# A GRU scan feeding a mixture of experts: gates in the order r, n, z, and another form of the new state

## The chip, the cores and the metric

The kernel runs on one NeuronCore of a Trainium2 chip. TensorE (PE) multiplies matrices and writes to PSUM, VectorE (DVE) and ScalarE (ACT) do the element-wise work, GpSimd (POOL) and SyncE (SP) issue DMAs here. The engines run side by side and wait for each other by semaphores. The metric is the device time of one execution in microseconds (us), lower is better.

## The reference

`x` has 8 sequences of 256 tokens with 512 features. A GRU runs over the 256 tokens; its states go through a mixture of 8 experts (two for each token) and a shared expert, and the result is added to `x`. The change touches the GRU alone:

```python
def cell(h, x):
    gi = x @ W_ih + b_ih
    gh = h @ W_hh + b_hh
    i_r, i_z, i_n = jnp.split(gi, 3, axis=-1)
    h_r, h_z, h_n = jnp.split(gh, 3, axis=-1)
    r = jax.nn.sigmoid(i_r + h_r)
    z = jax.nn.sigmoid(i_z + h_z)
    n = jnp.tanh(i_n + r * h_n)
    h_new = (1.0 - z) * n + z * h
    return (h_new, h_new)
```

Each state needs the one before it, so the 256 steps run one after the other.

## The kernel before, in words

**One step** goes round four engines. `recur` on PE multiplies the state by W_hh: 16 matmuls with the low half of the weights (L709, released by `g_hi`, the high half of the new state) and 16 with the high half (L715, which also need `g_lo`, its low half). They add up in one PSUM bank, `psG`, with 128 columns for each gate in the order r, z, n. The last one raises `step_mm`.

`step` on DVE then turns the gates round: L1061 transposes the 128 columns of r into `Tt`, L1063 the 256 columns of z and n. ACT's `place` (L1453) has already put the input's share of r and z beside them (`placed`), and n's place holds its bias. L1065 sums r, L1067 sums z and n. ACT takes tanh of r (L1467) and of z (L1469); a sigmoid is half of a tanh plus one half. L1070 makes (tanh r + 1) × n, L1072 halves it and adds the input's share, and ACT takes tanh n (L1471). Meanwhile DVE makes zc from tanh z (L1075) and zh = (tanh z + 1) × old state (L1077). L1080 multiplies zc by n; L1084 adds half of zh and writes the high half of the new state, which releases PE. L1086 writes the whole state `Hs`, L1089 the low half, and ACT copies both away (`keep`, L1483).

**Around the step** a planner places everything else (gate inputs of later tokens, conversion of weights, experts, the shared expert): each piece has an engine, a cost and a due step, and follows that step's gate work on its engine, in program order. DVE's planned work stands behind L1089 and ahead of the next L1061; PE's behind `recur`. Where PE has less than 1.2 us of planned work, `warm` (L870) issues filler matmuls into `psG`, once the gates have been transposed: `int((1.7 - load) / 0.165)` of them, ten where there is no planned work. The next `recur` follows them.

**Waits.** `e.wait_ge` puts a wait ahead of the next instruction of an engine; some instructions have two or three. Those that matter here:

```python
e.wait_ge(th_r, t + 1)
e.wait_ge(red_zn, t + 1)
...
e.wait_ge(g_m, t + 1)
e.wait_ge(g_zh, t + 1)
need(e, kept, t - 1)
```

The first two stand ahead of L1070, the other three ahead of L1084.

Of the kernel before, what the change touches and what calls it, by code (L numbers as in the profile page):

```python
# [7 lines left out]
ALU = mybir.AluOpType  # L8
# [316 lines left out]
def adaln_ffn(nc, x, xt, h0, wih, whh, bih, bhh, wr, wgu, wd, ident, const16, small, ids, rowinit, hpad, y):  # L325
    with ExitStack() as ctx:
# [68 lines left out]
        Hs, zh, qq, zc = [view(take(128), 32, F32) for _ in range(4)]  # L395
# [87 lines left out]
        def col(k):  # L483
# [42 lines left out]
        step_mm, tr_r, tr_zn, red_r, red_zn, g_q, g_w, g_zc, g_zh, g_m, g_H, g_hi, g_lo = (  # L526
            sem(s) for s in ("step_mm", "tr_r", "tr_zn", "red_r", "red_zn", "g_q", "g_w", "g_zc", "g_zh", "g_m",
                             "g_H", "g_hi", "g_lo"))
# [137 lines left out]
        def _(e):  # L666
# [200 lines left out]
            def warm(t, n):  # L867
                e.wait_ge(tr_zn, t + 1)
                for _ in range(n):
                    e.matmul(psG[:, 0:384], trih, whv[0][0][:, :, :, 0:32], start=True, stop=True)  # L870
# [50 lines left out]
        def _(e):  # L921
# [102 lines left out]
            e.tensor_tensor(hst[1][:, :, 0], c3(Hs), hst[1][:, :, 2], ALU.subtract).then_inc(h_start, 1)  # L1024
            link(e.tensor_scalar(bh, bh, col(C_SH), None, ALU.mult))
# [3 lines left out]
            e.tensor_copy(Tt[:, 8:12, 32:40], bh[:, 8:12].rearrange("p (c o) -> p c o", o=1)  # L1029
# [25 lines left out]
            def step(t):  # L1055
                gt = gi[t // SUB % 2][:, :, (t % SUB) * B:(t % SUB) * B + B]
                new = hst[t % 2]
                e.wait_ge(step_mm, t + 1)
                if t == 0:
                    e.wait_ge(h_start, 2)  # L1060
                e.transpose(Tt[:, 0:4, 0:32], psG[:, 0:128].rearrange("p (f m) -> p f m", m=32)).then_inc(tr_r, 1)  # L1061
                e.wait_ge(placed, t + 1)
                e.transpose(Tt[:, 4:12, 0:32], psG[:, 128:384].rearrange("p (f m) -> p f m", m=32)).then_inc(tr_zn, 1)  # L1063
                e.wait_ge(tr_r, t + 1)
                e.tensor_reduce(U3[:, 0:4], Tin[:, 0:4, 0:B], AX.X, ALU.add).then_inc(red_r, 1)  # L1065
                e.wait_ge(tr_zn, t + 1)
                e.tensor_reduce(U3[:, 4:12], Tin[:, 4:12, 0:B], AX.X, ALU.add).then_inc(red_zn, 1)  # L1067
                e.wait_ge(th_r, t + 1)
                e.wait_ge(red_zn, t + 1)
                e.scalar_tensor_tensor(out=qq, in0=Ur, scalar=1.0, in1=Un, op0=ALU.add, op1=ALU.mult).then_inc(g_q, 1)  # L1070
                e.wait_ge(g_q, t + 1)
                e.scalar_tensor_tensor(out=c3(qq), in0=c3(qq), scalar=0.5, in1=gt[:, 8:12, :],  # L1072
                                       op0=ALU.mult, op1=ALU.add).then_inc(g_w, 1)
                e.wait_ge(th_z, t + 1)
                e.tensor_scalar(zc, Uz, -1.0, col(C_NH), ALU.add, ALU.mult).then_inc(g_zc, 1)  # L1075
                need(e, g_H, t)
                e.scalar_tensor_tensor(out=zh, in0=Uz, scalar=1.0, in1=Hs, op0=ALU.add, op1=ALU.mult).then_inc(g_zh, 1)  # L1077
                e.wait_ge(th_n, t + 1)
                e.wait_ge(g_zc, t + 1)
                e.tensor_tensor(zc, zc, qq, ALU.mult).then_inc(g_m, 1)  # L1080
                e.wait_ge(g_m, t + 1)
                e.wait_ge(g_zh, t + 1)
                need(e, kept, t - 1)
                e.scalar_tensor_tensor(out=new[:, :, 2], in0=c3(zh), scalar=0.5, in1=c3(zc),  # L1084
                                       op0=ALU.mult, op1=ALU.add).then_inc(g_hi, 1)
                e.scalar_tensor_tensor(out=Hs, in0=zh, scalar=0.5, in1=zc, op0=ALU.mult, op1=ALU.add).then_inc(g_H, 1)  # L1086
                e.wait_ge(g_H, t + 1)
                e.wait_ge(g_hi, t + 1)
                e.tensor_tensor(new[:, :, 0], c3(Hs), new[:, :, 2], ALU.subtract).then_inc(g_lo, 1)  # L1089

# [283 lines left out]
        def _(e):  # L1374
# [69 lines left out]
            def place(t):  # L1444
                s = t // SUB
                gt = gi[s % 2][:, :, (t % SUB) * B:(t % SUB) * B + B]
                if s < 2:
                    e.wait_ge(gi_ev_a, 6)
                    e.wait_ge(gi_ev_v, 6)
                else:  # L1450
                    e.wait_ge(ld_gi[s % 2], 16 * (s // 2))
                need(e, red_zn, t)
                e.activation(Tt[:, 0:8, 32:40], gt[:, 0:8], ACT.Copy).then_inc(placed, 1)  # L1453
# [11 lines left out]
            def step(t):  # L1465
                e.wait_ge(red_r, t + 1)
                e.activation(Ur, Ur, ACT.Tanh, scale=reg_tr).then_inc(th_r, 1)  # L1467
                e.wait_ge(red_zn, t + 1)
                e.activation(Uz, Uz, ACT.Tanh, scale=reg_tr).then_inc(th_z, 1)  # L1469
                e.wait_ge(g_w, t + 1)  # L1470
                e.activation(qq, qq, ACT.Tanh, scale=reg_tn).then_inc(th_n, 1)  # L1471
                if t + 1 < T:
                    place(t + 1)
# [315 lines left out]
```

## Time and profile before

| | us |
|---|---|
| median of 3 runs (1243.89 to 1246.08) | 1245.4 |
| the profiled execution | 1245.05 |
| its span, first to last instruction | 1243.2 |
| PE busy (share of the span) | 1063.4 (86%) |
| DVE busy | 856.2 (69%) |
| ACT busy | 568.8 (46%) |
| PE idle ahead of L709 | 95.2 |
| DVE idle ahead of L1061 | 152.5 |

The granted TensorE clock is .99 of its full 2.4 GHz on average. The timeline of an engine lists start, duration and, in brackets, the idle time ahead of an instruction. The chain of waits follows the work that ended last back from the end; "issue" in it is time in which the engine waited for nothing that the profile shows, and DVEq is an instruction that DVE's sequencer handles alone, such as a wait. DVE's instructions overlap a little: the next one may start some .08 us before the end of the one ahead of it.

### The profile page before, as it was taken

To read this page: it belongs to the slowest core of one execution; us is meant where nothing else is said; L and a number is where in the kernel's file an instruction comes from. 1 tells how busy PE (TensorE), PEld (TensorE's weight loads), DVE (VectorE), ACT (ScalarE), POOL (GpSimd) and SP (SyncE) were. 2 spreads that over 40 slices of the span, in tenths; PEclk is the share of its full clock that TensorE was granted. 3 is DMA by queue.
4 is the path that set the end of the run, shared out by engine and by line. 5 is a ranking of instruction groups with operands and counts; after the bars stand their busy time and mean duration, and the time that the engine had idled before them with its cause. 6 is when DMAs were issued, how large, how long until landed. Compare 5 with 4: busy or idle time off the path is not lost.

```text
span 1243.2 us, 35302 instructions
## 1 busy us (share of the span) xinstructions
PE 1063.4 (86%) x13360; PEld 644.4 (52%) x13360; DVE 856.2 (69%) x3767; ACT 568.8 (46%) x1849; POOL 197.7 (16%) x207
## 2 busy tenths in 40 slices
PE   2789888777998899899899989998999898869996
PEld 2556555455564455455555545554555454435674
DVE  5898888588788887767777777777677778311232
ACT  5755545555554444344445434443444344433332
POOL 0100100201011211211210121112013101323331
PEclk9999999899999999999999999999999999999998
DMA  8923554546156561722362226233513512788652
GB/s 304 411 82 96 191 213 171 78 170 256 65 197 225 123 211 19 250 86 57 34 215 78 52 44 218 57 62 113 169 19 70 232 33 62 278 298 246 179 119 35
DMA packets 66443, 180.75 MB, mean 145 GB/s; under 512 B 7578, under 2 KB 40128, under 8 KB 58816
## 3 DMA queue, kind: packets, MB, share of 16 engines
q1 hardware_dynamic: 45632, 106.43, 23.5%
q0 software_dynamic: 20640, 72.06, 22.8%
q8 instruction: 106, 1.74, 0.6%
q14 instruction: 65, 0.53, 0.1%
HBM read 135.18 MB, written 52.08 MB: 151 GB/s over the span
## 4 chain that ended last, share of the span: by engine, by line
PE 47%; DVE 29%; DMA 9%; issue 8%; ACT 6%; POOL 0%; another core or an unknown queue 0%; DVEq 0%; POOLq 0%; SPq 0%; ACTq 0%
PE psG L709 15%; PE psG L715 12%; DMA y<-arena 7%; DVE arena L1063 5%; DVE arena L1061 4%; PE psU L772 4%; DVE arena L1067 4%; ACT arena L1471 3%; PE psU L782 3%; DVE arena L1070 3%; DVE arena L1080 3%; DVE arena L1072 3%; DVE arena L1084 3%; PE psD L794 3%; PE psG L870 2%
## 5 line engine op out<-in xcount | busy, mean ns | idle before, releaser
L709 PE MATMUL psG<-arena 128*32 128x384 f16 x4096 | 214.4, 330 | 95.2 <-DVE arena L1084 88.4
L715 PE MATMUL psG<-arena 128*32 128x384 f16 x4096 | 211.7, 326 | 0.5 <-issue 0.5
L1467 ACT ACTIVATE arena<-arena 128x32 f32<-128x32 f32 x256 | 58.5, 228 | 333.5 <-DVE arena L1065 329.7
L772 PE MATMUL psU<-arena 128*128 128x256 f16 x1536 | 194.8, 273 | 0.2 <-DVE arena L957 0.2
L709 PEld LDWEIGHTS psG<-arena 128*32 128x32 f16 x4096 | 86.2, 96 | 198.3 <-DVE arena L1084 164.6
L1061 DVE STREAM_TRANSPOSE arena<-psG 128x128 f32<-128x128 f32 x256 | 81.0, 316 | 152.5 <-PE psG L715 142.6
L772 PEld LDWEIGHTS psU<-arena 128*128 128x128 f16 x1536 | 144.9, 98 | 45.8 <-issue 11.4
L1677 POOL DMA_INDIRECT y<-arena x53 | 84.3, 1590 | 397.4 <-ACT arena L1581 243.4
L715 PEld LDWEIGHTS psG<-arena 128*32 128x32 f16 x4096 | 109.9, 97 | 57.9 <-issue 1.4
L1063 DVE STREAM_TRANSPOSE arena<-psG 128x256 f32<-128x256 f32 x256 | 104.1, 407 | 0.0
L794 PE MATMUL psD<-arena 128*128 128x512 f16 x384 | 96.2, 382 | 0.2 <-DVE arena L1283 0.2
L1471 ACT ACTIVATE arena<-arena 128x32 f32<-128x32 f32 x256 | 58.7, 229 | 76.9 <-DVE arena L1072 76.6
L1067 DVE TENSOR_REDUCE arena<-arena 128x64 f32<-128x192 f32 x256 | 90.7, 354 | 0.0
L841 PE MATMUL psS<-arena 128*128 128x512 f16 x360 | 88.9, 382 | 1.8 <-DVE arena L1305 1.4
L1483 ACT ACTIVATE arena<-arena 128x64 f16<-128x64 f16 x256 | 63.7, 249 | 36.2 <-DVE arena L1089 35.4
L1376 ACT ACTIVATE arena<-arena 128x1024 f16<-128x1024 f32 (+1 forms) x68 | 66.7, 989 | 28.9 <-DVE arena L957 22.8
L957 DVE SCALAR_TENSOR_TENSOR arena<-arena 128x1024 f16<-128x1024 f32 (+1 forms) x68 | 73.3, 1090 | 2.5 <-ACT arena L1376 2.3
L1070 DVE SCALAR_TENSOR_TENSOR arena<-arena 128x32 f32<-128x32 f32 x256 | 49.5, 193 | 34.8 <-ACT arena L1467 8.6
L694 PE MATMUL psS<-arena 128*128 128x256 f16 x528 | 68.0, 276 | 5.3 <-ACT arena L1406 3.9
L694 PE MATMUL psO<-arena 128*128 128x256 f16 x528 | 66.6, 273 | 4.2 <-ACT arena L1406 4.2
L1278 DVE SCALAR_TENSOR_TENSOR arena<-arena,psU 128x256 f32<-128x256 f32 x80 | 37.4, 476 | 41.1 <-ACT arena L1518 41.0
L870 PE MATMUL psG<-arena 128*128 128x384 f16 x269 | 49.3, 327 | 17.3 <-DVE arena L1063 16.5
(177 smaller groups left out, 1586.7 us busy)
## 6 DMA issues: line engine op xcount, KB each, us to landing
arena<-expert_weights SPq DMA_DIRECT2D x38, 1536.0 KB, 9.1
arena<-wgu POOLq DMA_DIRECT2D x32, 512.0 KB, 6.8
expert_weights<-arena POOLq DMA_DIRECT2D x9, 1536.0 KB, 5.7
gi_scratch<-arena SPq DMA_DIRECT2D x84, 128.0 KB, 2.2
arena<-gi_scratch SPq DMA_DIRECT2D x14, 768.0 KB, 6.6
arena<-wd POOLq DMA_DIRECT2D x16, 512.0 KB, 5.3
arena<-x SPq DMA_DIRECT2D x8, 512.0 KB, 3.9
hidden_rows<-arena SPq DMA_DIRECT2D x15, 256.0 KB, 2.4
```

Of the source, the lines that this page charges most:

```text
L694: r = e.matmul(ps, half(W_IH + fc // 4 * 4 + c, pw)[:, (fc % 4) * 128:(fc % 4) * 128 + 128], x_half(b, c // 2, px)[:, (c % 2) * 256:(c % 2 ...
L709: e.matmul(psG[32 * j:32 * j + 32, 0:384], prev[:, c, 2:6].rearrange("p q n -> p (q n)"), whv[c][1][:, :, :, 32 * j:32 * j + 32], start=(c ...
L715: r = e.matmul(psG[32 * j:32 * j + 32, 0:384], prev[:, c, 0:4].rearrange("p q n -> p (q n)"), whv[c][0][:, :, :, 32 * j:32 * j + 32], star ...
L772: r = e.matmul(psU[u % 2][:, 256 * gu:256 * gu + N], half(W_GS + ex * 4 + c, pw)[:, o:o + 128], hh[:, 1 - ph, c, 0:N], start=(c == 0 and j ...
L794: r = e.matmul(psD[tc][:, 0:512], AH[u % 3][:, pa, tc * 128:tc * 128 + 128], half(W_DS + n, pw), start=(n == 0 and j == 0), stop=(n == 7 a ...
L841: r = e.matmul(psS[:, 0:512], hT[k % 2][:, ph, c], wst_half(k, c, pw), start=(c == 0 and j == 0), stop=(c == KC - 1 and j == 2))
L1061: e.transpose(Tt[:, 0:4, 0:32], psG[:, 0:128].rearrange("p (f m) -> p f m", m=32)).then_inc(tr_r, 1)
L1063: e.transpose(Tt[:, 4:12, 0:32], psG[:, 128:384].rearrange("p (f m) -> p f m", m=32)).then_inc(tr_zn, 1)
L1067: e.tensor_reduce(U3[:, 4:12], Tin[:, 4:12, 0:B], AX.X, ALU.add).then_inc(red_zn, 1)
L1070: e.scalar_tensor_tensor(out=qq, in0=Ur, scalar=1.0, in1=Un, op0=ALU.add, op1=ALU.mult).then_inc(g_q, 1)
L1471: e.activation(qq, qq, ACT.Tanh, scale=reg_tn).then_inc(th_n, 1)
L1677: e.indirect_dma_start(y, by(index), out, None, compute_op=ALU.add).then_inc(added, 16)
```

## The change

PE's columns of W_hh come in the order r, n, z (host side), and `Tt` and `Uv` hold the gates in that order. One transpose now takes r and n together (256 columns), a second one z (128 columns). The three gates are summed one by one: r and n ahead of the transpose of z, z between the two products that lead to n. `red_zn` becomes `red_n` and `red_z`, `tr_zn` becomes `tr_z`. zc is gone: zh is (tanh z + 1) × `Hh`, where `Hh` is half of the old state, made at the end of the step before; mm is (tanh z − 1) × n, and the new state is mm × (−½ scale) + zh. ACT's tanh of z waits for `red_z`, `place` writes to two places that no longer lie side by side, and `warm` waits for `tr_z`. Several waits are also written in another order. The planner's numbers are the same.

```diff
-        Hs, zh, qq, zc = [view(take(128), 32, F32) for _ in range(4)]
+        Hs, Hh, zh, qq, mm = [view(take(128), 32, F32) for _ in range(5)]
...
-        Ur, Uz, Un = Uv[:, 0:32], Uv[:, 32:64], Uv[:, 64:96]
+        Ur, Un, Uz = Uv[:, 0:32], Uv[:, 32:64], Uv[:, 64:96]
...
             def warm(t, n):
-                e.wait_ge(tr_zn, t + 1)
+                e.wait_ge(tr_z, t + 1)
...
             def step(t):
...
-                e.wait_ge(step_mm, t + 1)
+                e.wait_ge(placed, t + 1)
                 if t == 0:
                     e.wait_ge(h_start, 2)
-                e.transpose(Tt[:, 0:4, 0:32], psG[:, 0:128].rearrange("p (f m) -> p f m", m=32)).then_inc(tr_r, 1)
-                e.wait_ge(placed, t + 1)
-                e.transpose(Tt[:, 4:12, 0:32], psG[:, 128:384].rearrange("p (f m) -> p f m", m=32)).then_inc(tr_zn, 1)
-                e.wait_ge(tr_r, t + 1)
+                e.wait_ge(step_mm, t + 1)
+                e.transpose(Tt[:, 0:8, 0:32], psG[:, 0:256].rearrange("p (f m) -> p f m", m=32)).then_inc(tr_rn, 1)
+                e.wait_ge(tr_rn, t + 1)
                 e.tensor_reduce(U3[:, 0:4], Tin[:, 0:4, 0:B], AX.X, ALU.add).then_inc(red_r, 1)
-                e.wait_ge(tr_zn, t + 1)
-                e.tensor_reduce(U3[:, 4:12], Tin[:, 4:12, 0:B], AX.X, ALU.add).then_inc(red_zn, 1)
+                e.tensor_reduce(U3[:, 4:8], Tin[:, 4:8, 0:B], AX.X, ALU.add).then_inc(red_n, 1)
+                e.transpose(Tt[:, 8:12, 0:32], psG[:, 256:384].rearrange("p (f m) -> p f m", m=32)).then_inc(tr_z, 1)
+                e.wait_ge(red_n, t + 1)
                 e.wait_ge(th_r, t + 1)
-                e.wait_ge(red_zn, t + 1)
                 e.scalar_tensor_tensor(out=qq, in0=Ur, scalar=1.0, in1=Un, op0=ALU.add, op1=ALU.mult).then_inc(g_q, 1)
+                e.wait_ge(tr_z, t + 1)
+                e.tensor_reduce(U3[:, 8:12], Tin[:, 8:12, 0:B], AX.X, ALU.add).then_inc(red_z, 1)
                 e.wait_ge(g_q, t + 1)
                 e.scalar_tensor_tensor(out=c3(qq), in0=c3(qq), scalar=0.5, in1=gt[:, 8:12, :],
                                        op0=ALU.mult, op1=ALU.add).then_inc(g_w, 1)
+                need(e, g_half, t)
                 e.wait_ge(th_z, t + 1)
-                e.tensor_scalar(zc, Uz, -1.0, col(C_NH), ALU.add, ALU.mult).then_inc(g_zc, 1)
-                need(e, g_H, t)
-                e.scalar_tensor_tensor(out=zh, in0=Uz, scalar=1.0, in1=Hs, op0=ALU.add, op1=ALU.mult).then_inc(g_zh, 1)
+                e.scalar_tensor_tensor(out=zh, in0=Uz, scalar=1.0, in1=Hh, op0=ALU.add, op1=ALU.mult).then_inc(g_zh, 1)
                 e.wait_ge(th_n, t + 1)
-                e.wait_ge(g_zc, t + 1)
-                e.tensor_tensor(zc, zc, qq, ALU.mult).then_inc(g_m, 1)
+                e.scalar_tensor_tensor(out=mm, in0=Uz, scalar=-1.0, in1=qq, op0=ALU.add, op1=ALU.mult).then_inc(g_m, 1)
+                need(e, kept, t - 1)
+                e.wait_ge(g_zh, t + 1)
                 e.wait_ge(g_m, t + 1)
-                e.wait_ge(g_zh, t + 1)
-                need(e, kept, t - 1)
-                e.scalar_tensor_tensor(out=new[:, :, 2], in0=c3(zh), scalar=0.5, in1=c3(zc),
+                e.scalar_tensor_tensor(out=new[:, :, 2], in0=c3(mm), scalar=col(C_NH), in1=c3(zh),
                                        op0=ALU.mult, op1=ALU.add).then_inc(g_hi, 1)
-                e.scalar_tensor_tensor(out=Hs, in0=zh, scalar=0.5, in1=zc, op0=ALU.mult, op1=ALU.add).then_inc(g_H, 1)
+                e.scalar_tensor_tensor(out=Hs, in0=mm, scalar=col(C_NH), in1=zh, op0=ALU.mult, op1=ALU.add).then_inc(g_H, 1)
+                e.wait_ge(g_hi, t + 1)
                 e.wait_ge(g_H, t + 1)
-                e.wait_ge(g_hi, t + 1)
                 e.tensor_tensor(new[:, :, 0], c3(Hs), new[:, :, 2], ALU.subtract).then_inc(g_lo, 1)
+                e.tensor_scalar(Hh, Hs, 0.5, None, ALU.mult).then_inc(g_half, 1)
```

On DVE, one step of the scan, from the first transpose to the high half of the new state, before. The names in brackets are the semaphores waited for; of several, the last one rides on the instruction, and those named ahead of it are a separate waiting instruction in front of it.

```order
L1061 STREAM_TRANSPOSE arena<-psG 128x4x32 [waits step_mm]
L1063 STREAM_TRANSPOSE arena<-psG 128x8x32 [waits placed]
L1065 TENSOR_REDUCE arena<-arena 128x32 [waits tr_r]
L1067 TENSOR_REDUCE arena<-arena 128x64 [waits tr_zn]
L1070 SCALAR_TENSOR_TENSOR arena<-arena 128x32 [waits red_zn,th_r]
L1072 SCALAR_TENSOR_TENSOR arena<-arena 128x32 [waits g_q]
L1075 TENSOR_SCALAR arena<-arena 128x32 [waits th_z]
L1077 SCALAR_TENSOR_TENSOR arena<-arena 128x32 [waits g_H]
L1080 TENSOR_TENSOR arena<-arena 128x32 [waits g_zc,th_n]
L1084 SCALAR_TENSOR_TENSOR arena<-arena 128x4x8 [waits kept,g_zh,g_m]
```

The same place on DVE after the change.

```order
L1064 STREAM_TRANSPOSE arena<-psG 128x8x32 [waits step_mm,placed]
L1066 TENSOR_REDUCE arena<-arena 128x32 [waits tr_rn]
L1067 TENSOR_REDUCE arena<-arena 128x32
L1068 STREAM_TRANSPOSE arena<-psG 128x4x32
L1071 SCALAR_TENSOR_TENSOR arena<-arena 128x32 [waits th_r,red_n]
L1073 TENSOR_REDUCE arena<-arena 128x32 [waits tr_z]
L1075 SCALAR_TENSOR_TENSOR arena<-arena 128x32 [waits g_q]
L1079 SCALAR_TENSOR_TENSOR arena<-arena 128x32 [waits th_z,g_half]
L1081 SCALAR_TENSOR_TENSOR arena<-arena 128x32 [waits th_n]
L1085 SCALAR_TENSOR_TENSOR arena<-arena 128x4x8 [waits g_m,g_zh,kept]
```

The transpose of z stands behind two sums, the sum of z between the two products; step_mm, th_r, th_z and g_m have moved from the end of the brackets to the front.

On PE, a step without planned work, before: the products of the step, the filler matmuls and the next products.

```order
L715 MATMUL psG<-arena 32x384 [waits g_lo]
L715 MATMUL psG<-arena 32x384 x15
L870 MATMUL psG<-arena 128x384 [waits tr_zn]
L870 MATMUL psG<-arena 128x384 x9
L709 MATMUL psG<-arena 32x384 [waits g_hi]
```

The same place on PE after the change.

```order
L716 MATMUL psG<-arena 32x384 [waits g_lo]
L716 MATMUL psG<-arena 32x384 x15
L871 MATMUL psG<-arena 128x384 [waits tr_z]
L871 MATMUL psG<-arena 128x384 x9
L710 MATMUL psG<-arena 32x384 [waits g_hi]
```

The order is the same; the fillers hang on the transpose of z, the second of the two, which now stands behind the sums of r and n.

## Rows read from the trace of the kernel before

**Rows 1.** Costliest groups: busy us, mean ns | idle us before, and releaser.

```profile
L709 PE MATMUL psG<-arena 128*32 128x384 f16 x4096 | 214.4, 330 | 95.2 <-DVE arena L1084 88.4
...
L1070 DVE SCALAR_TENSOR_TENSOR arena<-arena 128x32 f32<-128x32 f32 x256 | 49.5, 193 | 34.8 <-ACT arena L1467 8.6
...
L870 PE MATMUL psG<-arena 128*128 128x384 f16 x269 | 49.3, 327 | 17.3 <-DVE arena L1063 16.5
```

**Rows 2.** Chain of waits, one step: start us, us, what.

```profile
646.14 0.28 DVE arena L1067
646.42 0.03 issue
646.45 0.02 DVEq L1069
646.47 0.04 issue
646.52 0.20 DVE arena L1070
...
647.71 0.83 PE psG L709 x16
```

**Rows 3.** Timeline of DVE, the same step: start us, us, instruction [idle before].

```profile
645.35 0.32 DVE L1061 STREAM_TRANSPOSE arena<-psG 128x128 f32<-128x128 f32 x1 [1.26 <-PE psG L715]
645.59 0.41 DVE L1063 STREAM_TRANSPOSE arena<-psG 128x256 f32<-128x256 f32 x1
645.92 0.22 DVE L1065 TENSOR_REDUCE arena<-arena 128x32 f32<-128x96 f32 x1
646.06 0.35 DVE L1067 TENSOR_REDUCE arena<-arena 128x64 f32<-128x192 f32 x1
646.52 0.19 DVE L1070 SCALAR_TENSOR_TENSOR arena<-arena 128x32 f32<-128x32 f32 x1
646.75 0.19 DVE L1072 SCALAR_TENSOR_TENSOR arena<-arena 128x32 f32<-128x32 f32 x1
646.85 0.23 DVE L1075 TENSOR_SCALAR arena<-arena 128x32 f32<-128x32 f32 x1
...
647.23 0.19 DVE L1080 TENSOR_TENSOR arena<-arena 128x32 f32<-128x32 f32 x1
647.46 0.19 DVE L1084 SCALAR_TENSOR_TENSOR arena<-arena 128x32 f16<-128x32 f32 x1
...
649.25 0.32 DVE L1061 STREAM_TRANSPOSE arena<-psG 128x128 f32<-128x128 f32 x1 [0.88 <-PE psG L715]
```

**Rows 4.** Timeline of ACT, the same step.

```profile
646.17 0.23 ACT L1467 ACTIVATE arena<-arena 128x32 f32<-128x32 f32 x1 [1.73 <-DVE arena L1065]
646.45 0.23 ACT L1469 ACTIVATE arena<-arena 128x32 f32<-128x32 f32 x1
646.97 0.23 ACT L1471 ACTIVATE arena<-arena 128x32 f32<-128x32 f32 x1 [0.29 <-DVE arena L1072]
647.11 0.24 ACT L1453 ACTIVATE arena<-arena 128x64 f32<-128x64 f32 x1
```

**Rows 5.** One line's instructions: ns min/median/max, first and last start us.

```profile
L1061 DVE STREAM_TRANSPOSE arena<-psG x256: 294/317/318, 51.2 to 1064.9; 128x128 f32<-128x128 f32 x128
```

**Rows 6.** The same of separate waits that stand for two semaphores, mostly L1084's.

```profile
L348 DVEq EVENT_SEMAPHORE  x284: 21/50/50, 25.0 to 1078.7; - x142
```

**Rows 7.** Chain of waits, a step with ten filler matmuls.

```profile
385.48 0.32 DVE arena L1061
...
386.18 1.80 PE psG L870 x10
...
389.45 0.32 DVE arena L1061
```

**Rows 8.** Stretch of 4 us: busy us of each engine, granted clock, DMA share, GB/s.

```profile
244.00:248.00 4.00, 3.04 (x25) 1.66 (x28) 2.62 (x14) 2.16 (x6) 0.00 (x0) 0.50 0.72 164
```

**Rows 9.** Timeline of PE just before that stretch.

```profile
240.22 0.83 PE L709 MATMUL psG<-arena 128*32 128x384 f16 x16 [1.97 <-issue]
```

More of the change, by code:

```diff
@@ L524, in adaln_ffn @@
             sem(s) for s in ("gi_mm", "gi_ev_a", "gi_ev_v", "bias_ready", "h_start", "router_w"))
-        step_mm, tr_r, tr_zn, red_r, red_zn, g_q, g_w, g_zc, g_zh, g_m, g_H, g_hi, g_lo = (
-            sem(s) for s in ("step_mm", "tr_r", "tr_zn", "red_r", "red_zn", "g_q", "g_w", "g_zc", "g_zh", "g_m",
-                             "g_H", "g_hi", "g_lo"))
+        step_mm, tr_rn, tr_z, red_r, red_n, red_z, g_q, g_w, g_zh, g_m, g_H, g_hi, g_lo, g_half = (
+            sem(s) for s in ("step_mm", "tr_rn", "tr_z", "red_r", "red_n", "red_z", "g_q", "g_w", "g_zh", "g_m",
+                             "g_H", "g_hi", "g_lo", "g_half"))
         th_r, th_z, th_n, placed, kept = (sem(s) for s in ("th_r", "th_z", "th_n", "placed", "kept"))
@@ L1024, in _ @@
             e.tensor_tensor(hst[1][:, :, 0], c3(Hs), hst[1][:, :, 2], ALU.subtract).then_inc(h_start, 1)
+            link(e.tensor_scalar(Hh, Hs, 0.5, None, ALU.mult))
             link(e.tensor_scalar(bh, bh, col(C_SH), None, ALU.mult))
@@ L1028, in _ @@
             linked()
-            e.tensor_copy(Tt[:, 8:12, 32:40], bh[:, 8:12].rearrange("p (c o) -> p c o", o=1)
+            e.tensor_copy(Tt[:, 4:8, 32:40], bh[:, 8:12].rearrange("p (c o) -> p c o", o=1)
                           .broadcast_to([P, KC, B])).then_inc(h_start, 1)
@@ L1451, in place @@
                     e.wait_ge(ld_gi[s % 2], 16 * (s // 2))
-                need(e, red_zn, t)
-                e.activation(Tt[:, 0:8, 32:40], gt[:, 0:8], ACT.Copy).then_inc(placed, 1)
+                need(e, red_z, t)
+                e.activation(Tt.rearrange("p (g f) m -> p g f m", g=3)[:, 0:3:2, :, 32:40],
+                             gt[:, 0:8].rearrange("p (g f) n -> p g f n", g=2), ACT.Copy).then_inc(placed, 1)
             place(0)
@@ L1467, in step @@
                 e.activation(Ur, Ur, ACT.Tanh, scale=reg_tr).then_inc(th_r, 1)
-                e.wait_ge(red_zn, t + 1)
+                e.wait_ge(red_z, t + 1)
                 e.activation(Uz, Uz, ACT.Tanh, scale=reg_tr).then_inc(th_z, 1)
@@ L1764 @@
         "wih": c(rows(L0_cond_W_ih).reshape(128, 4, 3, 512).transpose(0, 2, 1, 3).reshape(128, 6144)),
-        "whh": c(rows(L0_cond_W_hh).reshape(128, 6144)),
+        "whh": c(rows(L0_cond_W_hh).reshape(128, 4, 3, 512)[:, :, [0, 2, 1]].reshape(128, 6144)),
         "bih": c(np.asarray(L0_cond_b_ih).reshape(12, 128).T),
```

## The prediction

> **What bounds the kernel now.** I read the costliest groups first [rows 1]. The matmuls of the recurrence (L709, L715) stand ahead of everything, yet PE sits idle 95.2 us before L709, 88.4 us of it until DVE's L1084 is done. So the 256 time steps form one chain: PE makes the products, DVE and ACT make the gates, and L1084 writes the high half of the new state, which releases PE. The chain of waits and the DVE timeline show one step [rows 2, 3]: transposes at 645.35 (L1061), new state at 647.46 (L1084, 2.11 us later), next products at 647.71, next transposes at 649.25. The period is 3.90 us. In many steps the planned PE work just fills the gap; in the others PE waits. Either way a longer gate chain is paid in full, and a shorter one only where PE was idle. The first and the last transposes stand at 51.2 and 1064.9 us [rows 5]: 255 periods of 3.975 us on average, so 1013.7 us of the 1243.2 us span hang on this period. What stands before and after it the change hardly touches (one more small operation ahead of step 0, another order of W_hh's columns on the host).
>
> One thing in these rows decides the case. L1072 starts .04 us after the end of L1070, which it waits for (646.52 + .19 = 646.71, then 646.75), and L1084 starts .04 after L1080 (647.23 + .19 = 647.42, then 647.46) [rows 3]; tanh (L1471) is as quick: .23 from 646.97, and L1080 follows at 647.23 [rows 3, 4]. But L1070, which needs the sums of L1067 (ending 646.41) and tanh r (ending 646.40), starts at 646.52, .11 later. The chain of waits says why [rows 2]: between the two there is an instruction of its own, L1069, the second `wait_ge` of two; .03 until it starts, .02 for itself, .04 until L1070. In the built program, of several waits written ahead of an instruction the first rides on the instruction itself, and the later ones become a separate waiting instruction ahead of it. Whether the wait that ends last is the first or a later one is the difference between .03 and .10, that is .07 us. Over all 256 steps L1070 shows 34.8 us of idle time ahead of it [rows 1]; 256 times .10 is 26 of them.
>
> In the kernel before the late wait is the one that rides along in three places of four: the transposes (one wait), L1080 (tanh n first, g_zc second) and L1084 (g_m first). The change writes the late wait last everywhere: placed before step_mm, red_n before th_r, g_half before th_z, kept and g_zh before g_m.
>
> **The change part by part**, in us after the first transpose's start, from the durations of [rows 3, 4]; before, that start is .05 behind the last product.
> Start. step_mm now stands in the separate instruction: + .07. No row has such a wait on PE; L1069, which waits for a reduce, is the nearest. Bounds 0 and .07.
> r. The transpose of 256 columns takes .41 (L1063). The sum of r waits for it: .03 later, .44 (no row shows that hop alone; L1067 starts .06 behind L1063, so up to .06). It ends at .66 (.22, L1065), tanh r runs .69 to .92 (.03 hop and .23, L1467). The sum of n at .58 and the transpose of z from .72 to 1.04 lie under that.
> First product (L1070 before, 1.17): its late wait is th_r, separate: .92 + .10 = 1.02. Were it riding along, .96, as DVE would be free from the transposes.
> Sum of z. .11 behind it (the spacing of L1072 and L1075), 1.13 to 1.35; it now stands ahead of the second product. That one could start at 1.02 + .23 = 1.25, and DVE is free at 1.13 + .14 = 1.27: 1.27 against 1.40 before.
> tanh z and n. tanh z runs 1.38 to 1.61. tanh n could start at 1.27 + .19 + .03 = 1.49, but ACT has tanh z in hand; ACT's next instruction starts .14 behind one (646.97 and 647.11 for L1471 and the copy after it; the queue allows no less), so 1.52 to 1.75.
> zh. It needs tanh z, and that is the separate wait: 1.61 + .10 = 1.71. The next DVE instruction can start .11 later.
> mm. 1.82, bound by zh and no longer by tanh n (1.75 + .03 = 1.78). Before: 1.88. The lead is .06 by now.
> New state. mm ends at 2.01. Its wait g_m is separate and shares the instruction with g_zh: such waits for two take 50 ns where one takes 21 [rows 6]. So .10 + .03: 2.15 against 2.11. Bounds: .10 and .13; I take .13, as the row has it.
> Together: + .04 in the chain and + .07 at its start, **+ .11 us a step**, period 4.00. With a single wait's price at L1084 it is .08, with a later hop behind the transpose .14.
>
> What the change takes away besides, one DVE instruction (zc) between w and mm, lay under tanh n. What it adds, Hh = Hs/2 behind the low half, is an instruction of up to .23 (L1075, the same kind); it lies in DVE's wait for PE, which is .88 in [rows 3] even with one planned operation in that gap. In 119 steps the planner gives DVE 1.2 us or more and this cover is thin; there up to .02 a step could show. I put 0 and keep 2.4 us for the range. The low half waits for g_H the expensive way too, but PE needs it only after the 16 products of the high half, .83 us [rows 2], and it is written well inside them.
>
> Filler matmuls. In steps without planned PE work the kernel runs ten matmuls (L870) into the same bank, released by the last transpose. The planner's arithmetic gives 20 such steps; 269 matmuls in all [rows 1]. There they bind already: released at 386.18, .70 behind the transposes' start, 1.80 long with the next products right behind them, period 3.97 [rows 7]. The last transpose is now that of z, ending at 1.04 and not at .65, and the first starts .07 late. So + .46 a step, 20 times: **9.2 us**. In two steps with eight of them they begin to bind (+ .2 each); with fewer the chain still covers them.
>
> Late tanh r. In some 14 steps ACT is late with tanh r for other work; 34.8 − 26 = 8 us of [rows 1] are these waits. There the lead ahead of the first product is lost: + .07 for the separate wait and + .18 behind it (2.15 − 1.02 = 1.13 against .94), .25 each, 3.5 us; at least .11 each.
>
> Sum: 222 × .11 + 9.2 + 3.5 = 37 us. The profiled execution took 1245.05 us (span 1243.2), .35 us under the median of 1245.4. 1245.05 + 37 = **1282 us**.
>
> The separate wait before L1070 takes .10 where a riding one takes .03 [rows 2, 3]. A rule speaks against counting on that: the Trainium skill, "VectorE: DVE Perf Modes", section "The DRAIN you can't avoid", says that a semaphore between VectorE operations costs nothing extra, and advises to save operations and not semaphores. By it the sum would be that of rival 1, 1226 us; for a wait that is an instruction of its own the trace does not agree.
>
> **Rivals.**
> 1. The separate waits cost no more than the others; faster. Then: start at .05, first product .96, second 1.21 (DVE free behind the sum of z), tanh n about 1.45, mm 1.71, state 1.94 against 2.11. A gain of .17 a step, but only where PE is idle; 236 × .17 would be 40 us, and a step that the planner has filled gains nothing. I put two thirds, 27 us (an estimate; the 95.2 us of idle time [rows 1] are .37 a step, unevenly spread), less 20 × .39 for the fillers: 1226. For it: no row has a signal of PE or ACT as the late one in such a wait. Against it: L1069, 256 times. The chain breaks even at .05 for the separate wait instead of .07 (each of the three on the path adds up); with the fillers the whole breaks even at about .03. 6 in 100.
> 2. Some of the waits are cheaper (step_mm is caught while DVE idles, the pair costs as one): the chain grows by 0 to .07, 1255 to 1270. 10 in 100.
> 3. TensorE's clock. At 244 to 248 us it was granted .50 (1.2 GHz) [rows 8], after PE had sat idle for 1.97 us in one go [rows 9]. The change lengthens PE's pauses by .11, in the filler steps to 1.2 us. If the clock fell there, a step's products would take some 2.3 instead of 1.5 us and the fillers twice 1.8: 20 × 2.6 = 52 us more, 1334. Against it: 1.2 is well short of 1.97. 4 in 100.
> That the stall around 240 us itself (some 5 us) comes out longer or shorter is inside the range.
>
> **How the numbers follow.** The forecast has 80 in 100, and gives 1282. Its range: 222 steps at .08 give 30 us, at .14 44 us; with the thin cover and the stall (−5 to +5), 1270 to 1296. To reach 8 in 10 I take half of rival 2 in: 1264 to 1296. About .2% is what a measurement of this kernel can tell from no change. Faster by over .2%: 6 in 100; within .2%: 3; slower: 91.
>
> **What would show it.** Right: the period of steps without fillers near 4.00; the first transpose .12 behind the last product and not .05; the first product .10 behind tanh r; the state .13 behind mm; mm starting behind zh and not behind tanh n; fillers released 1.1 us behind the transposes' start, period 4.43 there. Wrong: the state .04 behind mm, or mm right behind tanh n, or the clock under 1.0 in filler steps.

## The result, and the profile after

The changed kernel takes **1331.58 us** (median; 1330.11 to 1333.72), the kernel before on the same chip 1246.17: ratio 1.0679, 95% interval 1.0661 to 1.0696. It is slower by 85 us, where 37 were forecast, and the time lies outside the range of 1264 to 1296. The direction and the two mechanisms named first hold; some instructions were costed too short, and one edit of the diff was not costed at all.

The profiled execution spans 1329.6 us. These are rows of its page, costliest groups of instructions (columns as in [rows 1]).

```profile
L710 PE MATMUL psG<-arena 128*32 128x384 f16 x4096 | 213.7, 329 | 159.9 <-DVE arena L1085 156.1
...
L1064 DVE STREAM_TRANSPOSE arena<-psG 128x256 f32<-128x256 f32 x256 | 115.0, 449 | 122.4 <-PE psG L716 121.0
...
L1079 DVE SCALAR_TENSOR_TENSOR arena<-arena 128x32 f32<-128x32 f32 x256 | 49.4, 193 | 68.7 <-ACT arena L1472 68.2
...
L1085 DVE SCALAR_TENSOR_TENSOR arena<-arena 128x32 f16<-128x32 f32 x256 | 64.8, 253 | 36.9 <-DVE arena L1081 0.5
...
L871 PE MATMUL psG<-arena 128*128 128x384 f16 x269 | 49.3, 327 | 36.1 <-DVE arena L1068 36.1
```

PE's products are as long as before, but PE now waits 159.9 us for the new state, against 95.2 for L709 in [rows 1]. L1085 has 36.9 us of idle time ahead of it, 256 × .144, after an instruction that itself takes .18. It also takes 253 ns where its predecessor took 193, with 9.8 us of idle time ahead of it (256 × .038):

```profile
L1084 DVE SCALAR_TENSOR_TENSOR arena<-arena 128x32 f16<-128x32 f32 x256 | 49.4, 193 | 9.8 <-DVE arena L1080 1.3
```

The timeline of DVE, one ordinary step (compare [rows 3]):

```profile
698.71 0.45 DVE L1064 STREAM_TRANSPOSE arena<-psG 128x256 f32<-128x256 f32 x1 [0.73 <-PE psG L716]
699.19 0.26 DVE L1066 TENSOR_REDUCE arena<-arena 128x32 f32<-128x96 f32 x1
699.37 0.25 DVE L1067 TENSOR_REDUCE arena<-arena 128x32 f32<-128x96 f32 x1
699.54 0.31 DVE L1068 STREAM_TRANSPOSE arena<-psG 128x128 f32<-128x128 f32 x1
699.83 0.19 DVE L1071 SCALAR_TENSOR_TENSOR arena<-arena 128x32 f32<-128x32 f32 x1
699.94 0.25 DVE L1073 TENSOR_REDUCE arena<-arena 128x32 f32<-128x96 f32 x1
...
700.55 0.19 DVE L1079 SCALAR_TENSOR_TENSOR arena<-arena 128x32 f32<-128x32 f32 x1 [0.27 <-ACT arena L1472]
700.66 0.18 DVE L1081 SCALAR_TENSOR_TENSOR arena<-arena 128x32 f32<-128x32 f32 x1
700.99 0.25 DVE L1085 SCALAR_TENSOR_TENSOR arena<-arena 128x32 f16<-128x32 f32 x1
...
702.90 0.45 DVE L1064 STREAM_TRANSPOSE arena<-psG 128x256 f32<-128x256 f32 x1 [0.78 <-PE psG L716]
```

The period is 4.20 us (4.00 was forecast, 3.90 in [rows 3]). And ACT in the same step, where tanh z (L1472) finds ACT idle, and tanh n (L1474) starts .14 behind it, while tanh z still runs:

```profile
699.49 0.23 ACT L1470 ACTIVATE arena<-arena 128x32 f32<-128x32 f32 x1 [0.91 <-DVE arena L1066]
700.22 0.23 ACT L1472 ACTIVATE arena<-arena 128x32 f32<-128x32 f32 x1 [0.51 <-DVE arena L1073]
700.36 0.21 ACT L1474 ACTIVATE arena<-arena 128x32 f32<-128x32 f32 x1
```

The chain of waits through the same step (start, us, what) names the separate waits:

```profile
698.62 0.03 issue
698.64 0.02 DVEq L1063
698.66 0.05 issue
...
700.46 0.03 issue
700.49 0.02 DVEq L1078
700.51 0.04 issue
...
700.86 0.03 issue
700.88 0.05 DVEq L1084
700.93 0.06 issue
700.99 0.26 DVE arena L1085
701.25 0.04 issue
701.30 0.83 PE psG L710 x16
```

Three of the four places named in the prediction stand on the chain, each with a waiting instruction of its own (DVEq): .10 ahead of the transposes and of L1079, .14 ahead of L1085, where two semaphores share it. The fourth is L1071: it starts .11 behind tanh r (699.49 + .23, then 699.83). The chain leads to it through L1068 instead, but in experiment 1, where L1068 starts and ends as it does here, L1071 starts .06 earlier, so the wait is what holds it. PE starts .31 after the start of L1085; before it was .25 (647.46 and 647.71 in [rows 2, 3]).

The same view in a step with ten filler matmuls (compare [rows 7]), and the stretch of that step by engine (its column 1.00 is the granted clock, as in [rows 8]):

```profile
414.92 0.46 DVE arena L1064
...
416.11 1.80 PE psG L871 x10
417.91 0.77 PE psG L710 x16
...
419.45 0.46 DVE arena L1064
```

```profile
414.90:419.45 4.55, 3.34 (x44) 1.85 (x45) 3.32 (x17) 2.72 (x8) 0.56 (x1) 1.00 0.72 302
```

The fillers start 1.19 behind the transposes and set a period of 4.53; the clock stays at its upper level, 2.4 GHz.

**Where the time went.** The row of L1064 gives the first and the last transpose:

```profile
L1064 DVE STREAM_TRANSPOSE arena<-psG x256: 426/449/451, 51.3 to 1150.8; 128x256 f32<-128x256 f32 x128
```

That is 1099.5 us for 255 periods against 1013.7 in [rows 5]: 85.8 us, so all of the loss is in the scan. Taken step by step from the starts of L1061 and L1064 in the two traces: the 20 filler steps lost 11.1 us (.56 each), 17 steps whose first product comes late, 15 of them for a late tanh r, 8.4 (.49 each), and the other 218 steps 66.2 (.304 each; their median is .305). Among the 218 the stall around 240 us is 2.6 us shorter in one step than before, and others are longer by about as much.

### The profile page after: what moved, and what is told of

Read it like the earlier page. It is cut to its first block, busy times and chain, and to the rows that moved or that the text cites. A ratio compares the mean times of both kernels' runs of the same rounds, so it can differ in the third digit from the quotient of the medians.

```text
span 1329.6 us, 35813 instructions
## 1 busy us (share of the span) xinstructions
PE 1064.8 (80%) x13360; PEld 644.4 (48%) x13360; DVE 894.0 (67%) x4024; ACT 545.3 (41%) x1849; POOL 197.8 (15%) x207
## 4 chain that ended last, share of the span: by engine, by line
DVE 44%; PE 28%; issue 11%; DMA 8%; ACT 6%; DVEq 2%; POOL 1%; POOLq 0%; SPq 0%; ACTq 0%
PE psG L710 11%; PE psG L716 9%; DVE arena L1064 8%; DMA y<-arena 6%; DVE arena L1066 4%; DVE arena L1085 4%; ACT arena L1472 4%; DVE arena L958 4%; DVE arena L1079 3%; DVE arena L1071 3%; DVE arena L1073 3%; DVE arena L1067 3%; PE psU L783 3%; DVE arena L1068 3%; PE psG L871 2%
## 5 line engine op out<-in xcount | busy, mean ns | idle before, releaser
L710 PE MATMUL psG<-arena 128*32 128x384 f16 x4096 | 213.7, 329 | 159.9 <-DVE arena L1085 156.1
L710 PEld LDWEIGHTS psG<-arena 128*32 128x32 f16 x4096 | 86.0, 96 | 263.0 <-DVE arena L1085 229.8
L1064 DVE STREAM_TRANSPOSE arena<-psG 128x256 f32<-128x256 f32 x256 | 115.0, 449 | 122.4 <-PE psG L716 121.0
L1472 ACT ACTIVATE arena<-arena 128x32 f32<-128x32 f32 x256 | 58.7, 229 | 131.2 <-DVE arena L1073 130.7
L1079 DVE SCALAR_TENSOR_TENSOR arena<-arena 128x32 f32<-128x32 f32 x256 | 49.4, 193 | 68.7 <-ACT arena L1472 68.2
L1085 DVE SCALAR_TENSOR_TENSOR arena<-arena 128x32 f16<-128x32 f32 x256 | 64.8, 253 | 36.9 <-DVE arena L1081 0.5
L1068 DVE STREAM_TRANSPOSE arena<-psG 128x128 f32<-128x128 f32 x256 | 78.3, 306 | 0.0
L1066 DVE TENSOR_REDUCE arena<-arena 128x32 f32<-128x96 f32 x256 | 66.6, 260 | 8.8
```

What stands on the lines that cost most here:

```text
L710: e.matmul(psG[32 * j:32 * j + 32, 0:384], prev[:, c, 2:6].rearrange("p q n -> p (q n)"), whv[c][1][:, :, :, 32 * j:32 * j + 32], start=(c ...
L1064: e.transpose(Tt[:, 0:8, 0:32], psG[:, 0:256].rearrange("p (f m) -> p f m", m=32)).then_inc(tr_rn, 1)
L1068: e.transpose(Tt[:, 8:12, 0:32], psG[:, 256:384].rearrange("p (f m) -> p f m", m=32)).then_inc(tr_z, 1)
L1079: e.scalar_tensor_tensor(out=zh, in0=Uz, scalar=1.0, in1=Hh, op0=ALU.add, op1=ALU.mult).then_inc(g_zh, 1)
L1085: e.scalar_tensor_tensor(out=new[:, :, 2], in0=c3(mm), scalar=col(C_NH), in1=c3(zh), op0=ALU.mult, op1=ALU.add).then_inc(g_hi, 1)
```

## The experiments

Medians below are of all 256 steps, counted from the start of the first transpose. What "before" means in a ratio is the kernel before, run beside that kernel on the same chip.

**1. The order of the waits alone** (a_late_first): the changed kernel with the late wait written first, at five places.

```diff
-                e.wait_ge(placed, t + 1)
-                e.wait_ge(step_mm, t + 1)
+                e.wait_ge(step_mm, t + 1)
+                e.wait_ge(placed, t + 1)
...
-                e.wait_ge(red_n, t + 1)
-                e.wait_ge(th_r, t + 1)
+                e.wait_ge(th_r, t + 1)
+                e.wait_ge(red_n, t + 1)
```

In the same way th_z before g_half, g_m before g_zh and kept, and g_H before g_hi.

> The changed kernel with its waits in another order: at the four places on the chain (transpose of r and n, first product, zh, new state) the wait that ends last is written first and so rides on the instruction. Nothing else is changed. Theory (a separate waiting instruction costs .07 us more, for two semaphores .11): start of the transposes .05 behind the last product and not .12; first product .03 behind tanh r; new state .03 behind mm; period 4.20 to about 3.91, so 222 x .29 + 20 x .07 = 66 us less, 1266 us. Rival (semaphores cost nothing extra, the loss is elsewhere): 1332 us, the period stays at 4.20.

Measured 1263.29 us, ratio 1.0157 (1.0121 to 1.0192); period 3.92. The chain of waits, one step:

```profile
701.26 0.24 ACT arena L1470
701.50 0.04 issue
701.54 0.17 DVE arena L1071
...
702.18 0.02 issue
702.21 0.19 DVE arena L1079
...
702.53 0.03 issue
702.55 0.26 DVE arena L1085
```

No DVEq instruction is left on the chain: tanh r to L1071 is .04 (.11 in the changed kernel), tanh z to L1079 .03, L1081 to L1085 .03. The transposes start .05 behind the end of the last product's record instead of .12 (medians). The order of lines that compute nothing is worth .0522 of the kernel before, 65 us of the 85.

**2. The mirror of it** (b_late_last): the kernel before with the late wait written last at two places.

```diff
-                e.wait_ge(th_n, t + 1)
                 e.wait_ge(g_zc, t + 1)
+                e.wait_ge(th_n, t + 1)
...
-                e.wait_ge(g_m, t + 1)
-                e.wait_ge(g_zh, t + 1)
                 need(e, kept, t - 1)
+                e.wait_ge(g_zh, t + 1)
+                e.wait_ge(g_m, t + 1)
```

> The kernel before with two places of its waits turned round: ahead of L1080 g_zc first and th_n second, ahead of L1084 kept and g_zh first and g_m last. Nothing else is changed. Theory: L1080 starts .10 behind tanh n and not .03, L1084 .14 behind L1080 and not .03, so + .18 a step: 236 x .18 + 20 x .10 = 44 us more, 1290 us. Rival (the order of waits costs nothing): 1246 us.

Measured 1280.52, ratio 1.0296 (1.026 to 1.0332), less than expected by 10 us, but of the same kind. Page of this kernel, costliest groups:

```profile
L1084 DVE SCALAR_TENSOR_TENSOR arena<-arena 128x32 f16<-128x32 f32 x256 | 49.5, 193 | 35.0 <-DVE arena L1080 1.7
```

35.0 us of idle time ahead of L1084, .137 a time. L1080 starts .07 later than before and L1084 .17: the single wait costs .07 more and the pair .10 more than a riding one. The period grew by the same .17, to 4.06. So the price holds in the other kernel too, whose instructions are otherwise untouched.

**3. The scalar from a column** (b_column): in the kernel before, the constant .5 of L1084 and L1086 is read from a column in SBUF (one number for each partition) that holds .5. In the changed kernel L1085 and L1087 read such a column, C_NH.

```diff
+            link(e.memset(col(43), 0.5))
...
-                e.scalar_tensor_tensor(out=new[:, :, 2], in0=c3(zh), scalar=0.5, in1=c3(zc),
+                e.scalar_tensor_tensor(out=new[:, :, 2], in0=c3(zh), scalar=col(43), in1=c3(zc),
...
-                e.scalar_tensor_tensor(out=Hs, in0=zh, scalar=0.5, in1=zc, op0=ALU.mult, op1=ALU.add).then_inc(g_H, 1)
+                e.scalar_tensor_tensor(out=Hs, in0=zh, scalar=col(43), in1=zc, op0=ALU.mult, op1=ALU.add).then_inc(g_H, 1)
```

> The kernel before, with the constant 0.5 in L1084 and L1086 taken from a column of scalars that holds 0.5. Nothing else is changed. Theory (such an operand costs .06 us and delays what waits for it by as much): L1084 takes .25 and not .19, period 3.89 to 3.95, 236 x .06 = 14 us more, 1259 us. Rival: the longer instruction starts PE no later, 1245 us.

Measured 1264.34, ratio 1.0105 (1.0076 to 1.0133); period 3.96, + .07. Page of this kernel (all lines one further down, so L1085 is L1084 of before):

```profile
L1085 DVE SCALAR_TENSOR_TENSOR arena<-arena 128x32 f16<-128x32 f32 x256 | 64.6, 252 | 9.9 <-DVE arena L1081 1.1
```

252 ns instead of 193, as in the changed kernel, and PE starts .31 behind its start instead of .25, the same .06 later.

**4. The column taken out of the changed kernel** (a_const). Here and in the three later kernels that say so, the scale of the state is fixed at 256 instead of being worked out from the data, so that a constant can stand in the instruction.

```diff
-                e.scalar_tensor_tensor(out=new[:, :, 2], in0=c3(mm), scalar=col(C_NH), in1=c3(zh),
+                e.scalar_tensor_tensor(out=new[:, :, 2], in0=c3(mm), scalar=-128.0, in1=c3(zh),
...
-                e.scalar_tensor_tensor(out=Hs, in0=mm, scalar=col(C_NH), in1=zh, op0=ALU.mult, op1=ALU.add).then_inc(g_H, 1)
+                e.scalar_tensor_tensor(out=Hs, in0=mm, scalar=-128.0, in1=zh, op0=ALU.mult, op1=ALU.add).then_inc(g_H, 1)
```

> The changed kernel with a constant in place of the column of numbers by which the new state is scaled (the scale of the state is fixed at 256, so that -128 can be written in the instruction); the waits stay as they are. Theory (an operand that is a column of scalars costs an instruction about .06 us, and delays PE by as much): L1085 takes .19 and not .25, PE starts .25 behind its start and not .31, period 4.20 to 4.14, 236 x .06 = 14 us less, 1317 us. Rival (the longer L1085 is a matter of its pair of waits or of where its operands lie): duration stays at .25, 1332 us.

Measured 1314.27, ratio 1.0559 (1.0524 to 1.0595); period 4.12. L1085 is back at 193 ns, with the waits' idle time still ahead of it:

```profile
L1085 DVE SCALAR_TENSOR_TENSOR arena<-arena 128x32 f16<-128x32 f32 x256 | 49.4, 193 | 34.3 <-DVE arena L1081 0.5
```

The column is worth .0120 of the kernel before, 15 us.

**5. Both edits together** (a_both: late waits first, scale fixed as in a_const).

> Both edits together: waits with the late one first, and the constant. Theory: period about 3.85, where PE is not full; filler steps still at about 4.46. 1248 us, so about the kernel before. If only one of the two causes is real, 1266 or 1317.

Measured 1249.78, ratio 1.004 (1.0019 to 1.0061); period 3.86. The two effects add up: 1.0679 − .0522 − .0120 = 1.0037. What is left of the change, the order r, n, z and the new form, has a period .04 below the kernel before, and yet the whole is no faster. Its filler steps still take 4.46, against 3.97 before: 20 × .49 = 10 us more, as much as 235 ordinary steps gain at .04 each.

**6. Why the sums take longer: an address?** (a_address). In the changed kernel `Hh` shifts what the gate sums are written to; here it lies behind them.

```diff
-        Hs, Hh, zh, qq, mm = [view(take(128), 32, F32) for _ in range(5)]
+        Hs, zh, qq, mm = [view(take(128), 32, F32) for _ in range(4)]
...
+        Hh = view(take(128), 32, F32)
```

> The changed kernel with the gate sums at the address that they have in the kernel before (Hh lies elsewhere). Nothing else is changed. Theory (an operation that starts from a wait takes .04 us longer than the same one queued behind another transpose): L1066 stays at .26 and L1064 at .45 us, 1332 us. Rival (where the sums lie): L1066 falls to .22, period 4.20 to 4.16 or so, 1322 us.

One execution: 1335.88 us. The transpose and the sum of r (L1065 and L1067 here, one line further down) are as long as in the changed kernel, so the address is not it:

```profile
L1065 DVE STREAM_TRANSPOSE arena<-psG 128x256 f32<-128x256 f32 x256 | 115.1, 450 | 127.8 <-PE psG L717 124.6
...
L1067 DVE TENSOR_REDUCE arena<-arena 128x32 f32<-128x96 f32 x256 | 66.6, 260 | 8.8
```

**7. Or the place behind a wait?** (b_zn_first). The kernel before with its two transposes exchanged, and the fillers released by the second as before.

```diff
-                e.transpose(Tt[:, 0:4, 0:32], psG[:, 0:128].rearrange("p (f m) -> p f m", m=32)).then_inc(tr_r, 1)
-                e.wait_ge(placed, t + 1)
                 e.transpose(Tt[:, 4:12, 0:32], psG[:, 128:384].rearrange("p (f m) -> p f m", m=32)).then_inc(tr_zn, 1)
+                e.wait_ge(placed, t + 1)
+                e.transpose(Tt[:, 0:4, 0:32], psG[:, 0:128].rearrange("p (f m) -> p f m", m=32)).then_inc(tr_r, 1)
```

> The kernel before with its two transposes exchanged: the 256 columns of z and n first, from the wait for the products, the 128 of r behind them. Theory (what starts from a wait is longer than what is queued behind a transpose): the 256 columns take .45 and not .41, the sum of r, now straight behind its transpose, .26 and not .22. It comes .13 to .2 us later, so the whole is slower, about 1285 us. Rival (columns of PSUM or of the target set the duration): .41 and .22 stay.

One execution: 1286.15 us.

```profile
L1061 DVE STREAM_TRANSPOSE arena<-psG 128x256 f32<-128x256 f32 x256 | 115.0, 449 | 154.7 <-PE psG L715 140.8
...
L1065 DVE TENSOR_REDUCE arena<-arena 128x32 f32<-128x96 f32 x256 | 66.7, 261 | 8.8
L1063 DVE STREAM_TRANSPOSE arena<-psG 128x128 f32<-128x128 f32 x256 | 70.0, 273 | 0.0
```

The same transpose of 256 columns takes 449 ns where it starts from a wait, and 407 where it stands right behind another transpose (before: .41 in [rows 3]). That of 128 columns takes 273 behind a transpose and 317 from a wait [rows 5]. The sum of r, which here finds the engine empty (8.8 us of idle time, 256 × .034), takes 261 instead of the 219 that it took behind a transpose. Place, not kind, decides these .04.

**8. Fewer fillers** (a_fill7): the changed kernel with at most seven.

```diff
-                    warm(t, int((1.7 - PLAN.load("PE", t)) / 0.165))
+                    warm(t, min(7, int((1.7 - PLAN.load("PE", t)) / 0.165)))
```

> The changed kernel with at most seven filler matmuls in a step instead of ten; nothing else. In the changed kernel the fillers start 1.13 us behind the first transpose and take .18 each; ten of them make the period 4.53 in about 20 steps, against 4.20 in the others. With seven (three times .18 = .54 less) the gate chain should end last again, so about 4.20 to 4.25 there: 20 x .3 = 6 us less, about 1325 us, and a granted clock of .99 as before. Rival (the fillers hold the clock up, and fewer of them let it fall to the lower level in those steps): those 20 steps get longer, not shorter, and the time is over 1332.

Measured 1323.6, ratio 1.0639 (1.0624 to 1.0654, against 1.0661 to 1.0696 of the changed kernel). The steps that had ten fillers take 4.20 instead of 4.53: 20 × .33 = 6.6 us. The time falls and does not rise, so the rival falls. In the stretches read around such steps, from 407 to 419 us, the granted clock is 1.00. In one of the twenty it is not:

```profile
483.10:489.90 6.80, 5.49 (x51) 2.17 (x46) 4.56 (x17) 1.93 (x8) 1.18 (x2) 0.50 0.63 260
```

That step is 1.5 us longer than the others; in the step ahead of it PE had sat idle for 1.70 us in one go. Fewer fillers are not needed for that: the same step ran at .51 with ten of them in a_const (476 to 483 us), and with ten and the same 1.70 us of idle time in the changed kernel the clock stayed at 1.00.

**9. The three edits together** (a_both_fill7: a_both with that cap; scale fixed as in a_const).

> The changed kernel with its waits late-first, the state's scale as a constant (its scale is fixed at 256 here) and at most seven fillers. Without the fillers' cap that was 1249.8 us, 1.004 of the kernel before, with a period of 3.856 (kernel before: 3.892). If the fillers, which the second transpose releases .4 later than before, are all that keeps this order of gates from being ahead, the time falls by 20 x .4 = 8 us to about 1241, .997 of the kernel before. If not, it stays at 1.002 or more and another part of the average period (3.980 per step without fillers) holds the time.

Measured 1235.44, ratio .9926 (.991 to .9941), some 6 us less than expected. In the traces the filler steps fall from 4.46 to 3.97, 20 × .49 = 9.8 us. The rest of the 14 us between the two ratios lies, in the two profiled executions, in single longer steps: the stall around 240 us, and in a_both a filler step at a granted clock of .51 (739.5 to 743 us) that takes 6.09 us. Why these differ isn't explained. Even seven fillers still bind here; two steps in a row, in the chain of waits:

```profile
385.29 1.31 PE psG L871 x7
...
389.29 1.31 PE psG L871 x7
```

They are 4.00 apart, against 3.86 for ordinary steps. So with the price of waits and column gone and with fewer fillers, the new order and form do gain, by .7%. The kernel before was not run with fewer fillers; its filler steps are .08 above its ordinary ones, so some 1.5 us of the 9 (20 × .08, an estimate) may be the cap's and not the order's.

**10. A short first transpose** (a_three: a_both_fill7 with three transposes of 128 columns; scale fixed as in a_const).

```diff
-                e.transpose(Tt[:, 0:8, 0:32], psG[:, 0:256].rearrange("p (f m) -> p f m", m=32)).then_inc(tr_rn, 1)
+                e.transpose(Tt[:, 0:4, 0:32], psG[:, 0:128].rearrange("p (f m) -> p f m", m=32)).then_inc(tr_rn, 1)
+                e.transpose(Tt[:, 4:8, 0:32], psG[:, 128:256].rearrange("p (f m) -> p f m", m=32)).then_inc(tr_n, 1)
...
+                e.wait_ge(tr_n, t + 1)
                 e.tensor_reduce(U3[:, 4:8], Tin[:, 4:8, 0:B], AX.X, ALU.add).then_inc(red_n, 1)
```

> The same as a_both_fill7 with three transposes of 128 columns (r, n, z) instead of one of 256 and one of 128. The sum of r then waits for 128 columns (.32 us) and not for 256 (.45), but a third transpose takes .1 to .2 of DVE behind it. If the length of the first transpose is what the new order pays ahead of tanh r, the sum of r starts some .05 to .1 earlier and the period is 3.80 to 3.83 against 3.86: about 1233 to 1237 us. If DVE's occupancy up to the first product is what counts, the third transpose gives it back: no change or slower, 1241 or more.

Measured **1219.26, ratio .9802** (.979 to .9815); period 3.77. Its sum of r, in the costliest groups of DVE:

```profile
L1067 DVE TENSOR_REDUCE arena<-arena 128x32 f32<-128x96 f32 x256 | 55.9, 218 | 0.0
```

The gain is about twice that expected, and the effect of experiment 7 is the second half of it: the sum of r starts .046 earlier, and standing behind a transpose it is .042 shorter; .088 together, and the period fell by .086.

**11. The old order with the sums of z and n apart** (b_split_sums, and b_split_fill9 with at most nine fillers). The first product needs only n, so n is summed first.

```diff
-                e.tensor_reduce(U3[:, 4:12], Tin[:, 4:12, 0:B], AX.X, ALU.add).then_inc(red_zn, 1)
+                e.tensor_reduce(U3[:, 8:12], Tin[:, 8:12, 0:B], AX.X, ALU.add).then_inc(red_n, 1)
+                e.tensor_reduce(U3[:, 4:8], Tin[:, 4:8, 0:B], AX.X, ALU.add).then_inc(red_zn, 1)
...
                 e.wait_ge(th_r, t + 1)
-                e.wait_ge(red_zn, t + 1)
+                e.wait_ge(red_n, t + 1)
```

> The kernel before with one edit: the sum of z and n (L1067) becomes two, n first, and the first product waits for the sum of n alone. The separate wait is then over long before tanh r, which rides on the instruction. Theory: first product .03 behind tanh r, at 1.09 and not 1.17, period 3.89 to 3.81; paid out only where PE is idle, that is about 14 us less, 1231 us. Rival (the order of waits is no cause): 1245 us. If PE is the bound in more steps than I count: 1235 to 1240.

Measured 1232.07, ratio .9859 (.9836 to .9882); period 3.81. The first product (L1071 here, L1070 before) starts at 1.08 instead of 1.17, and its wait is short:

```profile
L1071 DVE SCALAR_TENSOR_TENSOR arena<-arena 128x32 f32<-128x32 f32 x256 | 49.3, 192 | 10.2 <-ACT arena L1468 9.9 <-issue 0.3
```

10.2 us ahead of it instead of 34.8 [rows 1]: the separate wait is still there, now for a sum that ends .10 ahead of tanh r, and hides beside it.

> The kernel before with the sums of n and z apart (that was 1232.1 us, .986 of the kernel before, period 3.81), and at most nine fillers instead of ten. With ten the fillers still set the period of about 20 steps (3.97); with nine it should be 3.81 there: 20 x .16 = 3 us less, about 1229 us, .984. If the clock falls with fewer fillers, it is over 1232.

Measured **1220.79, ratio .9807** (.9794 to .9821). The filler steps fell from 3.97 to 3.81 as expected, 20 × .16 = 3.2 us; by the ratios the gain over b_split_sums is 6.5 us. In the profiled executions the rest lies mostly in two places that no edit touched: in b_split_sums the granted clock is .50 from 245.5 to 248.9 and from 440.1 to 443.5 us, behind stretches in which PE sat idle for 3.94 and 2.36 us; in b_split_fill9 PE sat idle for .84 and .85 at the same matmuls, and the clock stayed at 1.00 from 100 to 1050 us. Why the waits differ stays open. This kernel computes the same as the kernel before, scale included, and can't be told from a_three: the intervals overlap. Both beat the two kernels of the case.

## Why the prediction went wrong, step by step

**Right.** The separate wait costs .07 more than a riding one: in the changed kernel .12 instead of .05 at the start, .10 behind tanh z, and .11 behind tanh r. The pair ahead of the new state takes .144, a little more than the .13 that was taken and was its upper bound; as 2.01 + .13 is 2.14 and not the 2.15 written, the two slips cancel by luck. mm starts .11 behind zh and no longer behind tanh n. The fillers bind harder, the clock stays up. The rows by which the prediction chose between its cases (L1069 against L1072 and L1084) were the right ones.

**Mis-sized: "r. The transpose of 256 columns takes .41 (L1063)" and the sums at .22 (L1065).** Both durations came from instructions that stand behind a transpose. In the changed kernel the 256 columns start from a wait, .449, the sum of r too, .260, and the sum of z stands behind a product, .254. So tanh r starts at .78 and not .69, tanh z at 1.51 and not 1.38, and the new state at 2.28 and not 2.15. The .13 at tanh z goes through zh and mm to the new state undiminished. Experiments 6 and 7 show for the transpose and the sum of r that it is the place and not the address; for the sum of z, some .03, it is read from rows alone.

**Missed: the edit of L1085's scalar.** The prediction costed L1085's wait and let the instruction itself be as long as L1084. The diff replaces a constant by `col(C_NH)` there. The column costs .06, on the path, and experiment 3 shows it alone. [rows 3] had a hint: L1075, which reads the same column but is another instruction, took .23 beside .19 for L1072 and L1080, and the prediction even quoted its .23 for another purpose.

Together .133 + .061 = .194 a step: the forecast of + .11 for 222 ordinary steps should have been + .304, which is what the 218 measured ones show. They account for 66.2 − 24.4 = 41.8 us of the 48.6 missed.

**The smaller terms.** Fillers: + .46 forecast, + .56 measured, 2 us; the transpose of z ends .1 later than assumed, by the same sums. Late tanh r: .25 in 14 steps forecast, .49 in 17 measured, 5 us. In ten of them, from step 24 to step 86, the wait and the chain behind tanh r cost .08 and .22 more than before (.07 and .18 forecast; medians) and the column .06; besides, tanh r itself ends .15 later behind the transposes than before, a term that the prediction did not have and whose cause is not shown. The .14 from tanh z to tanh n held in every step, but it is not the least that ACT's queue allows: the copy behind tanh n starts .12 behind it. The cover of Hh, costed at 0, shows nothing: 218 × .304 is explained without it.

**The range.** It allowed .08 to .14 a step, from the bounds of the waits. The durations had no bounds, since each was read from a row; but a row of another place bounds a duration, it doesn't give it.

**The rivals.** Rival 1 (separate waits cost nothing) falls with experiments 1 and 2; rival 2 (some are cheaper) too: the single ones cost what L1069 costs, the pair more. "VectorE: DVE Perf Modes" of the Trainium skill, section "The DRAIN you can't avoid", reports that a semaphore after each operation costs nothing extra; that is not what decides here: the number of semaphores is the same in a_late_first and in the changed kernel, and the time differs by 65 us. (The advice to save operations and not semaphores, which the prediction quotes with it, stands in the section "Rules for kernel authors" of the same text of the Trainium skill.) The Trainium skill's "Perfetto Trace Analysis", section "Identifying Dependency Chains", says that instructions that wait on several engines may have EventSemaphore instructions ahead of them; the trace agrees, with L1063, L1078 and L1084 as DVEq rows of .02 to .05 us. Rival 3 (the clock falls in filler steps) did not happen in the changed kernel: the granted clock is 1.00 in the stretch above and in the whole trace from 60 to 1150 us. The argument against it, that 1.2 us of idle time is well short of 1.97, was weaker than it looked: in a_fill7 the clock fell behind 1.70 us.

## What to carry to other kernels

Where an instruction has several waits, look up which of them rides on it, and let that be the one that ends last; in a chain that repeats 256 times, the order of such lines was worth 65 us of 1246. Take a duration from a row where the instruction stands in the same place, behind a wait or behind a transpose, and go through every operand of the diff, a scalar that becomes a column too. Before turning a whole order round, look for the one dependency that is too wide: splitting one sum in the old order brought 1.4%.

## What the runs showed of the hardware that was not expected

- A scalar from a column makes a 128x32 SCALAR_TENSOR_TENSOR .06 us longer (252 or 253 against 193 ns), in both kernels, and its consumer starts .06 later.
- The recorded duration of an instruction depends on what stands ahead of it: 256-column transpose 407 or 449 ns, 128-column transpose 274, 306 or 317 (behind a transpose, behind a sum, from a wait), sum of 128x96 to 128x32 218, 250 or 260.
- A waiting instruction costs the same for a signal of PE (.12 against .05), of ACT (tanh z, .10 against .03) and of DVE itself (L1069, .10 against .03): .07 more than a wait that rides along; for two semaphores .10 to .11 more.
- The fillers were not needed in such number: with seven or nine instead of ten the mean granted clock of the profiled executions was .988 to .992, against .984 (b_zn_first) to .993 (a_late_first) with ten.
- The clock's falls inside the scan differ from one execution to the next with PE's pauses nearly the same: behind 1.70 us of idle time ahead of L710 it fell to .50 in a_fill7 (483 us) and stayed at 1.00 in the changed kernel (483 us).
